# Queries from a centred W_q and a transposed x, their deviation applied while they are placed, in an attention + mixture-of-experts kernel

## The chip, the cores and the metric

The kernel runs on the 8 cores of one Trainium2 chip. Each core does one eighth of the work and none talks to another. The metric is the device time of the slowest core, in microseconds: 42.71 us for the kernel before, the median of three runs (42.67 to 42.72).

## The reference, cut to what matters

```python
# x (4, 256, 128), ctx (4, 256, 128), mask (4, 256, 256) of 0 and 1, int32; 16 heads of 8
def attention(query, ctx):                       # query = layernorm(x)
    Q, K, V = split(query @ w_q.T), split(ctx @ w_k.T), split(ctx @ w_v.T)
    scores = einsum('bhqd,bhkd->bhqk', Q, K) / sqrt(8)
    scores = where(mask == 0, -1e9, scores)
    return merge(einsum('bhqk,bhkd->bhqd', softmax(scores), V)) @ w_o.T + b_o
x = x + attention(layernorm(x), ctx)
x = x + ffn(layernorm(x))    # 32 experts, 8 chosen of 2 best groups of 4, plus a shared one
```

`layernorm` is `(x - mean) / sqrt(var + 1e-5)` over the 128 features, without gain or offset.

## The kernel before, in words

Each core takes 128 rows of x (half of one batch entry) against that entry's 256 context rows. There is one tile of everything, no outer loop over tokens. Every engine runs a list written out by hand, and semaphores join the lists; all `wait_ge` lines are in the code. An engine does its list strictly in order, so a wait holds up what stands behind it.

The front part makes the scores. SyncE issues the loads in the order x, `qpack` (identity, the 0/1 matrix `places`, W_q), mask, `vpack`, the bias rows `rows`, and the three FFN weights; ScalarE issues `kpack` (context transposed and W_k). TensorE spends the loading time on dummy products on constant ones (`keep_awake`, L327: nine, and four more behind the K product). VectorE takes mean and variance of x (L549 to L551), GpSimd raises the variance to -0.5 (L224), VectorE normalizes x (`xn`, L553), TensorE transposes it (L336), VectorE copies it out with the factor 1/sqrt(8) (L575), TensorE multiplies by W_q (L338). VectorE then spreads the 128 x 128 query block into `q_placed`, four copies of which copy t keeps only rows of head t in each group of four heads (`place_queries`, L560: two instructions of two copies each). GpSimd turns the mask into a bfloat16 `bias` of 0 or -2^100 (L227).

The 16 heads are 8 units of two heads; a unit's scores are 128 queries x 512 (two heads x 256 keys), one PSUM bank of `s_ps`, a ring of five. A bank is opened by a product of the identity with the bias (`masked`, L261), and the scores are added to it (`batch_scores`, L274): 8 products for units 0 to 3, then 8 for units 4 to 7. The ring's slots 0 to 4 are all opened ahead of the first scores.

Then each unit goes: row maximum on VectorE (`row_max`, L566), exponential on ScalarE (L482), transposition on TensorE (`turn`, L288), copy to SBUF on VectorE or ScalarE (`turned_copy`, L572 and L491), product with V (`sum_values`, L316). The second half projects, normalizes again, routes and runs the experts; the change leaves it as it is. On VectorE the statistics of `xb` (x plus the output bias; L602 and L605) stand between the units; GpSimd makes `xb` (L232) after `rows` has landed.

Of the kernel before, what the change touches and what calls it, by code (L numbers as in the profile page):

```python
# [16 lines left out]
I32 = mybir.dt.int32  # L17
ALU = mybir.AluOpType
# [3 lines left out]
P = 128  # L22
# [27 lines left out]
TAKEN = 3.0e38  # L50
WARM, FILL_COUNT = 9, 4

CTX0, WK0, KPACK = 0, S, S + P
ID0, PLACE0, WQ0, QPACK = 0, P, P + GH, P + GH + P
WV0, WO0, GW0, VPACK = 0, P, 2 * P, 2 * P + E
# [6 lines left out]

def build(nc, x, kpack, qpack, vpack, rows, mask, wgT, wuT, wdT, out):
    with ExitStack() as ctx:
        def sb(name, shape, dt=F32):
            return ctx.enter_context(nc.sbuf_tensor(name, shape, dt))
# [4 lines left out]
        def sem(name):  # L72
            return ctx.enter_context(nc.semaphore(name))
# [6 lines left out]
        row_sb = sb("row_sb", [P, D + E])  # L80
        mask_sb = sb("mask_sb", [P, S], I32)
# [61 lines left out]
        xn_ready, xnT_ps, xnT_ready = sem("xn_ready"), sem("xnT_ps"), sem("xnT_ready")  # L143
        k_ps, kT_ready = sem("k_ps"), sem("kT_ready")
# [56 lines left out]
        @block.sync  # L201
        def _(sp):
            sp.dma_start(x_sb[:, :], x).then_inc(d_x, 16)
            sp.dma_start(q_in[:, :], qpack).then_inc(d_q, 16)
            sp.dma_start(mask_sb[:, :], mask).then_inc(d_mask, 16)
            sp.dma_start(v_in[:, :], vpack).then_inc(d_v, 16)
            sp.dma_start(row_sb[:, :], rows.partition_broadcast(P)).then_inc(d_rows, 16)
            sp.dma_start(wg_sb[:, :], wgT).then_inc(d_wg, 16)
            sp.dma_start(wu_sb[:, :], wuT).then_inc(d_wu, 16)
            sp.dma_start(wd_sb[:, :, :], wdT).then_inc(d_wd, 16)  # L210
            sp.wait_ge(y_ready, 1)
            sp.dma_start(out, y_sb[:, :]).then_inc(stored, 16)
            sp.wait_ge(stored, 16)

        @block.gpsimd
        def _(pool):
            nc.gpsimd.memset(minus_half[:, :], -0.5)
            nc.gpsimd.memset(v_wide[:, :, :], 0.0)
# [40 lines left out]
        def _(pe):  # L259
            def mask_bias(place, heads):  # L260
                nc.tensor.matmul(place, identb[:, :], bias[:, :].unsqueeze(1).broadcast_to([P, heads, S]),  # L261
                                 start=True, stop=False, skip_group_check=True)

            def batch_scores(b):

                if b:
                    pe.wait_ge(q_placed_ready, 2)
                else:
                    pe.wait_ge(kT_ready, 1)
                    pe.wait_ge(q_placed_ready, 1)  # L270
                for i in range(UH):
                    for j in range(BATCH):
                        rows_of = slice(ROWS * j, ROWS * (j + 1))
                        last = nc.tensor.matmul(s_place(BATCH * b + j, i), q_placed[rows_of, UH * b + i, :], kT[rows_of, :],  # L274
                                                start=False, stop=True, skip_group_check=True)
                        if i == UH - 1:
                            last.then_inc(s_ready[j], 1)

            def masked(u):

                if u >= S_RING:
                    pe.wait_ge(p_ready, UH * (u - S_RING + 1))
                mask_bias(s_bank(u), UH)
# [186 lines left out]
        def _(act):  # L470
# [67 lines left out]
        def _(dve):  # L538
            chain = [0]

            def link(ins):
# [16 lines left out]
            def place_queries(b):  # L558
                heads = slice(UH * b, UH * (b + 1))
                nc.vector.tensor_tensor(q_placed[:, heads, :], q_place.unsqueeze(1).broadcast_to([P, UH, P]),  # L560
                                        place_rows[:, heads].unsqueeze(2).broadcast_to([P, UH, P]),
                                        ALU.mult).then_inc(q_placed_ready, 1)
# [182 lines left out]
```

## Time and profile before

| | |
|---|---|
| median of three runs | 42.71 us |
| the profiled execution | 42.95 us |
| span of its slowest core, core 1, first to last instruction | 41.1 us |
| spans of all cores | 39.9 to 41.1 us |
| PE, PEld busy | 83%, 58% of the span |
| DVE, ACT, POOL busy | 54%, 41%, 24% |
| DMA: moved, mean | 4.21 MB, 102 GB/s |
| chain that ended last | PE 56%, DVE 26%, ACT 7%, issue 5% |

### The profile page before, as it was taken

Reading aid. Unit: us, or ns where it says so; the run is one execution under the profiler, and the core shown is the slowest. Engines: PE = TensorE matmul, PEld = TensorE weight load, DVE = VectorE, ACT = ScalarE, POOL = GpSimd, SP = SyncE. Lnnn points to the kernel's source line nnn. Section 1 sums busy time; section 2 is a strip of 40 time slices with the busy share of each in tenths; the row PEclk is TensorE's granted clock in tenths of the full one; section 3 lists DMA queues with packets and bytes.
Section 4 is the critical chain, followed back from the end, with each engine's and each line's share of the span. In section 5 each row is a group of like instructions: output and inputs, shape, how many; then the busy total and the mean of one; then the engine's idle time right before and its main releaser. Section 6 shows DMA issues by size and latency. Waiting matters only on the chain.

```text
span 41.1 us, 750 instructions; the slowest of 8 cores (39.9 to 41.1 us)
## 1 busy us (share of the span) xinstructions
PE 34.1 (83%) x273; PEld 23.9 (58%) x273; DVE 22.3 (54%) x64; ACT 16.9 (41%) x53; POOL 10.0 (24%) x19
## 2 busy tenths in 40 slices
PE   2999999699929889559999979999999299499700
PEld 1332412345615266349676759899998299399500
DVE  0005220270499804999894242229898899984200
ACT  0850021000079997799874102579971043000000
POOL 4700500860000050000005005200190019990000
PEclk9999999999999999999999999999999999999999
DMA  0079829989989999600000000000000000000001
GB/s 0 0 260 223 60 37 232 314 288 373 347 279 330 330 322 356 220 17 16 0 0 0 0 0 0 0 0 16 0 8 0 0 0 0 0 0 0 0 19 44
DMA packets 1443, 4.21 MB, mean 102 GB/s; under 512 B 160, under 2 KB 1056, under 8 KB 1056
## 3 DMA queue, kind: packets, MB, share of 16 engines
q1 hardware_dynamic: 1296, 3.97, 33.6%
q10 hardware_dynamic: 144, 0.20, 1.4%
q8 instruction: 2, 0.03, 0.3%
q14 instruction: 1, 0.01, 0.1%
HBM read 4.10 MB, written 0.07 MB: 101 GB/s over the span
## 4 chain that ended last, share of the span: by engine, by line
PE 56%; DVE 26%; ACT 7%; issue 5%; DVEq 0%
PE s_ps L327 13%; PE o_ps L448 7%; PE o_ps L316 7%; ACT prob L482 7%; PE t_ps L288 5%; PE s_ps L274 5%; PE t_ps L431 5%; DVE minus_top L566 5%; DVE hid L633 4%; PE s_ps L261 4%; PE t_ps L332 3%; DVE gmask L661 3%; DVE probT L572 1%; DVE gw_sb L640 1%; PE t_ps L338 1%
## 5 line engine op out<-in xcount | busy, mean ns | idle before, releaser
L482 ACT ACTIVATE prob<-s_ps,minus_top 128x256 f32<-128x256 f32 x16 | 7.4, 482 | 5.9 <-DVE minus_top L566 5.8
L566 DVE TENSOR_REDUCE minus_top<-s_ps 128x2 f32<-128x512 f32 x8 | 5.1, 683 | 3.4 <-PE s_ps L274 3.4
L288 PE MATMUL t_ps<-q_in,prob 128*128 128x128 f32 x30 | 5.2, 288 | 1.7 <-DVE probT L572 0.9
L327 PE MATMUL s_ps<-const-bfloat16-1.0 128*32 128x512 bf16 x13 | 5.5, 594 | 0.8 <-PEq L737 0.8
L288 PEld LDWEIGHTS t_ps<-q_in,prob 128*128 128x128 f32 x30 | 3.1, 141 | 3.7 <-ACT prob L482 1.6
L448 PE MATMUL o_ps<-wd_sb,hid 128*128 128x128 f32 x34 | 4.5, 281 | 0.5 <-DVE hid L633 0.5
L407 PE MATMUL s_ps<-x2T,wg_sb 128*128 128x128 f32 x34 | 4.5, 277 | 0.0
L448 PEld LDWEIGHTS o_ps<-wd_sb,hid 128*128 128x128 f32 x34 | 4.0, 191 | 0.8 <-DVE hid L633 0.7
L407 PEld LDWEIGHTS s_ps<-x2T,wg_sb 128*128 128x128 f32 x34 | 4.1, 192 | 0.0
L254 POOL TENSOR_TENSOR gw_sb<-gate,wb 128x256 f32<-128x256 f32 (+1 forms) x3 | 3.3, 1118 | 2.9 <-ACT wb L535 2.9
L327 PEld LDWEIGHTS s_ps<-const-bfloat16-1.0 128*32 128x32 bf16 x13 | 1.6, 137 | 3.9 <-issue 3.9
L572 DVE COPY probT<-t_ps 128x512 f32<-128x512 f32 x5 | 3.4, 681 | 0.1
L482 ACT ACTIVATION_READ_ACCUMULATOR prob<-s_ps,minus_top 128x1 f32 x16 | 3.4, 213 | 0.0
L316 PE MATMUL o_ps<-probT,v_wide 128*32 128x128 f32 x64 | 3.0, 278 | 0.0
L531 ACT ACTIVATE gate<-s_ps 128x512 f32<-128x512 f32 (+2 forms) x6 | 2.6, 472 | 0.3 <-PE s_ps L407 0.3
L261 PE MATMUL s_ps<-bias,identb 128*128 128x512 bf16 x8 | 2.4, 380 | 0.4 <-ACT prob L482 0.3
L316 PEld LDWEIGHTS o_ps<-probT,v_wide 128*32 128x32 f32 x64 | 2.1, 109 | 0.6 <-issue 0.3
L431 PE MATMUL t_ps<-x1cT,wu_sb 128*128 128x128 f32 x16 | 2.2, 280 | 0.3 <-DVE x1cT L622 0.3
L633 DVE TENSOR_TENSOR hid<-gw_sb,early_wb 128x512 f32<-128x512 f32 x2 | 2.4, 1224 | 0.0
L274 PE MATMUL s_ps<-kT,q_placed 32*128 32x256 f32 x32 | 2.3, 400 | 0.0
L431 PEld LDWEIGHTS t_ps<-x1cT,wu_sb 128*128 128x128 f32 x16 | 2.0, 194 | 0.4 <-issue 0.4
L238 POOL TENSOR_SCALAR wo_centred<-v_in,wo_mean_var 128x128 f32<-128x128 f32 x1 | 0.6, 603 | 6.6 <-DVE wo_mean_var L590 6.6
(104 smaller groups left out, 43.8 us busy)
## 6 DMA issues: line engine op xcount, KB each, us to landing
wg_sb<-in_wgT SPq DMA_DIRECT2D x1, 1088.0 KB, 9.2
wu_sb<-in_wuT SPq DMA_DIRECT2D x1, 1088.0 KB, 11.9
wd_sb<-in_wdT SPq DMA_DIRECT2D x1, 1088.0 KB, 14.5
k_in<-in_kpack ACTq DMA_DIRECT2D x1, 192.0 KB, 3.1
v_in<-in_vpack SPq DMA_DIRECT2D x1, 144.0 KB, 5.7
q_in<-in_qpack SPq DMA_DIRECT2D x1, 130.0 KB, 2.9
mask_sb<-in_mask SPq DMA_DIRECT2D x1, 128.0 KB, 5.6
row_sb<-in_rows SPq DMA_DIRECT2D x1, 80.0 KB, 5.7
```

Source lines behind the costliest of these rows:

```text
L261: nc.tensor.matmul(place, identb[:, :], bias[:, :].unsqueeze(1).broadcast_to([P, heads, S]), start=True, stop=False, skip_group_check=True)
L274: last = nc.tensor.matmul(s_place(BATCH * b + j, i), q_placed[rows_of, UH * b + i, :], kT[rows_of, :], start=False, stop=True, skip_group_ ...
L288: last = nc.tensor.transpose(t_place(u, i)[:, c, :], prob[:, u, i, c * P:(c + 1) * P], ident)
L316: last = nc.tensor.matmul(o_ps[ROWS * r:ROWS * (r + 1), 0:P], v_wide[:, c, slot * P + ROWS * r:slot * P + ROWS * (r + 1)], probT[:, u, c, ...
L327: nc.tensor.matmul(bank[0:ROWS, :], ones[:, 0:ROWS], ones, start=True, stop=True, skip_group_check=True)
L407: last = nc.tensor.matmul(g_bank(k)[:, i * P:(i + 1) * P], wg_sb[:, (first + i) * P:(first + i + 1) * P], x2T[:, :], start=True, stop=True)
L431: last = nc.tensor.matmul(u_bank(k)[:, i * P:(i + 1) * P], wu_sb[:, (first + i) * P:(first + i + 1) * P], (x1cT if k in EARLY else x2T)[:, ...
L448: last = nc.tensor.matmul(o_ps[:, 0:D], hid[:, k, i * P:(i + 1) * P], wd_sb[:, first + i, :], start=(k == 0), stop=(k == NFG - 1 and i == ...
L482: nc.scalar.activation(prob[:, u, i, :], s_place(u, i), ACT.Exp, bias=minus_top[:, h:h + 1], accum_out=z[:, h:h + 1]).then_inc(p_ready, 1)
L566: nc.vector.tensor_reduce(minus_top[:, UH * u:UH * (u + 1)], s_bank(u).rearrange("q (i k) -> q i k", k=S), AX.X, ALU.max, negate=True).the ...
L572: nc.vector.tensor_copy(probT[:, u, :, :].rearrange("k c q -> k (c q)"), t_bank(u)).then_inc(pT_dve, 1)
L633: nc.vector.tensor_tensor(dst[:, k, 0:count * P].rearrange("f (i t) -> f i t", t=P), src[:, k, 0:count * P].rearrange("f (i t) -> f i t", ...
```

## The change

x comes a second time, transposed, in `qpack`, and so does the mask, as raw bits; the separate mask load is gone. `qpack` grows from 260 to 644 columns (130 to 322 KB) and stays second in SyncE's list; `rows` is now issued behind the first FFN weight. The normalized x is never built. Because centring x's features and then multiplying by W_q equals multiplying the raw x by a W_q whose columns are centred, TensorE multiplies a matrix of ones by W_q (column sums in every row), VectorE subtracts 1/128 of it from W_q (`wq_centred`), and the query product is `wq_centred` with xT. The deviation 1/sqrt(var + eps) is still missing: GpSimd makes it per row, TensorE transposes it, broadcast, into 128 x 128 (`rstdT`), ScalarE copies it out, and each of four placing instructions multiplies query block, placing column (which now holds 1/sqrt(8)) and `rstdT`. VectorE makes the bias. Seven dummies instead of nine, and none behind the K product. Slots 0, 1 and 4 of the ring are opened by the bias as before; in slots 2 and 3 the first scores open the bank and the bias is added behind them (`BIAS_LATER`), and it is that product that frees units 2 and 3 for their maxima. The statistics of `xb` move down VectorE's list.

```diff
-WARM, FILL_COUNT = 9, 4
+WARM = 7
+BIAS_LATER = (2, 3)
...
+        wq_sums_place, q_place = o_ps[:, 2 * P:3 * P], t_ps[:, 1, 0:P]
+        rstdT_place = t_ps[:, 0, S:S + P]
...
             sp.dma_start(q_in[:, :], qpack).then_inc(d_q, 16)
-            sp.dma_start(mask_sb[:, :], mask).then_inc(d_mask, 16)
             sp.dma_start(v_in[:, :], vpack).then_inc(d_v, 16)
+            sp.dma_start(wg_sb[:, :], wgT).then_inc(d_wg, 16)
             sp.dma_start(row_sb[:, :], rows.partition_broadcast(P)).then_inc(d_rows, 16)
-            sp.dma_start(wg_sb[:, :], wgT).then_inc(d_wg, 16)
...
+            nc.gpsimd.memset(all_ones[:, :], 1.0).then_inc(ones_set, 1)
...
-            pool.wait_ge(d_mask, 16)
-            nc.gpsimd.tensor_scalar(bias[:, :], mask_sb[:, :], 0.0, MASKED, ALU.is_equal,
-                                    ALU.mult).then_inc(bias_ready, 1)
...
                         last = nc.tensor.matmul(s_place(BATCH * b + j, i), q_placed[rows_of, UH * b + i, :], kT[rows_of, :],
-                                                start=False, stop=True, skip_group_check=True)
-                        if i == UH - 1:
+                                                start=(i == 0 and BATCH * b + j in BIAS_LATER), stop=(BATCH * b + j not in BIAS_LATER),
+                                                skip_group_check=True)
+                        if i == UH - 1 and BATCH * b + j not in BIAS_LATER:
                             last.then_inc(s_ready[j], 1)
...
             pe.wait_ge(d_k, 16)
             nc.tensor.matmul(k_place, wk, ctxT, start=True, stop=True).then_inc(k_ps, 1)
-            keep_awake(FILL_COUNT, m_ps)
+            pe.wait_ge(ones_set, 1)
             pe.wait_ge(d_q, 16)
-            pe.wait_ge(xn_ready, 1)
-            nc.tensor.transpose(xnT_place, xn[:, :], ident).then_inc(xnT_ps, 1)
-            pe.wait_ge(xnT_ready, 1)
-            nc.tensor.matmul(q_place, wq, xnT[:, :], start=True, stop=True).then_inc(q_ps, 1)
+            nc.tensor.matmul(wq_sums_place, all_ones[:, :], wq, start=True, stop=True).then_inc(wq_sums_ps, 1)
+            pe.wait_ge(rstd_ready, 1)
+            pe.wait_ge(kT_ready, 1)
+            nc.tensor.transpose(rstdT_place, rstd[:, :].broadcast_to([P, P]), ident).then_inc(rstdT_ps, 1)
+            pe.wait_ge(wq_centred_ready, 1)
+            nc.tensor.matmul(q_place, wq_centred[:, :], xT, start=True, stop=True).then_inc(q_ps, 1)
...
-            for u in range(S_RING):
-                masked(u)
+            masked(0)
+            masked(1)
             batch_scores(0)
+            for u in BIAS_LATER:
+                mask_bias(s_bank(u), UH, later=True).then_inc(s_ready[u], 1)
+            masked(4)
...
+            act.wait_ge(rstdT_ps, 1)
+            nc.scalar.activation(rstdT[:, :], rstdT_place, ACT.Copy).then_inc(rstdT_ready, 1)
...
-            dve.wait_ge(rstd_ready, 1)
-            nc.vector.tensor_scalar(xn[:, :], x_sb[:, :], mean_var[:, 0:1], rstd[:, :],
-                                    ALU.subtract, ALU.mult).then_inc(xn_ready, 1)
             dve.wait_ge(d_q, 16)
+            nc.vector.tensor_scalar(bias[:, :], mask_bits, 0.0, MASKED, ALU.is_equal, ALU.mult).then_inc(bias_ready, 1)
             nc.vector.tensor_copy(identb[:, :], ident).then_inc(identb_ready, 1)
+            dve.wait_ge(wq_sums_ps, 1)
+            nc.vector.scalar_tensor_tensor(out=wq_centred[:, :], in0=wq_sums_place, scalar=-1.0 / D, in1=wq,
+                                           op0=ALU.mult, op1=ALU.add).then_inc(wq_centred_ready, 1)
+            def place_queries(t):
+                nc.vector.scalar_tensor_tensor(out=q_placed[:, t, :], in0=q_place, scalar=place_rows[:, t:t + 1], in1=rstdT[:, :],
+                                               op0=ALU.mult, op1=ALU.mult).then_inc(q_placed_ready, 1)
...
-            dve.wait_ge(xnT_ps, 1)
-            nc.vector.tensor_scalar(xnT[:, :], xnT_place, QSCALE, None, ALU.mult).then_inc(xnT_ready, 1)
             dve.wait_ge(q_ps, 1)
-            place_queries(0)
-            place_queries(1)
+            dve.wait_ge(rstdT_ready, 1)
+            for t in range(GH):
+                place_queries(t)
```

TensorE's list from its start to the product that makes V, before (s_ps is the ring of scores, t_ps and o_ps other banks; the last row is the V product):

```order
L327 MATMUL s_ps<-const-bfloat16-1.0 32x512 x9
L332 MATMUL t_ps<-k_in 128x256
L327 MATMUL s_ps<-const-bfloat16-1.0 32x512 x4
L336 MATMUL t_ps<-q_in,xn 128x128
L338 MATMUL t_ps<-xnT,q_in 128x128
L261 MATMUL s_ps<-bias,identb 128x512 x5
L274 MATMUL s_ps<-kT,q_placed 128x256 x8
L348 MATMUL o_ps<-v_in,k_in 128x128 x2
```

The same stretch of the changed kernel:

```order
L330 MATMUL s_ps<-const-bfloat16-1.0 32x512 x7
L335 MATMUL t_ps<-k_in 128x256
L338 MATMUL o_ps<-q_in,all_ones 128x128
L341 MATMUL t_ps<-q_in,rstd 128x128
L343 MATMUL t_ps<-q_in,wq_centred 128x128
L263 MATMUL s_ps<-bias,identb 128x512 x2
L276 MATMUL s_ps<-kT,q_placed 128x256 x8
L263 MATMUL s_ps<-bias,identb 128x512 x3
L356 MATMUL o_ps<-v_in,k_in 128x128 x2
```

Six dummies went, one product (ones with W_q) came, and three of the five bias products now stand behind the scores.

VectorE's list from the row maxima of units 0 to 3 to the copies of units 4 and 5, before:

```order
L566 TENSOR_REDUCE minus_top<-s_ps 128x2 x4
L602 BN_STATS xb_stats<-xb 128x6
L572 COPY probT<-t_ps 128x512
L605 BN_AGGR xb_mean_var<-xb_stats 128x2
L566 TENSOR_REDUCE minus_top<-s_ps 128x2 x2
L572 COPY probT<-t_ps 128x512
L566 TENSOR_REDUCE minus_top<-s_ps 128x2
L572 COPY probT<-t_ps 128x512
L566 TENSOR_REDUCE minus_top<-s_ps 128x2
L572 COPY probT<-t_ps 128x512 x2
```

and in the changed kernel:

```order
L575 TENSOR_REDUCE minus_top<-s_ps 128x2 x4
L581 COPY probT<-t_ps 128x512
L575 TENSOR_REDUCE minus_top<-s_ps 128x2 x2
L581 COPY probT<-t_ps 128x512
L575 TENSOR_REDUCE minus_top<-s_ps 128x2
L581 COPY probT<-t_ps 128x512
L575 TENSOR_REDUCE minus_top<-s_ps 128x2
L617 BN_STATS xb_stats<-xb 128x6
L581 COPY probT<-t_ps 128x512
L620 BN_AGGR xb_mean_var<-xb_stats 128x2
L581 COPY probT<-t_ps 128x512
```

The two statistics instructions moved from around the copy of unit 0 to around the copy of unit 4, behind the last maximum.

## Rows read from the trace of the kernel before

**Rows 1.** Cores: us from first to last instruction, mean granted TensorE clock

```profile
core 0: 40.4 us, clock 1.000
core 1: 41.1 us, clock 0.998
```

**Rows 2.** Chain that ended last, core 1: start us, us, what

```profile
19.76 1.22 PE t_ps L288 x8
```

**Rows 3.** Timeline, core 1: start us, us, engine line op out<-in [idle before <-releaser]

```profile
0.76 4.00 PE L327 MATMUL s_ps<-const-bfloat16-1.0 128*32 128x512 bf16 x9 [0.76 <-PEq L737]
...
4.36 0.55 POOL L224 TENSOR_TENSOR rstd<-vareps,minus_half 128x1 f32<-128x1 f32 x1 [2.53 <-DVE vareps L551]
...
4.69 1.22 PE L332 MATMUL t_ps<-k_in 128*128 128x256 f32 x2
...
5.21 0.22 DVE L556 CAST identb<-q_in 128x128 bf16<-128x128 f32 x1
...
5.95 0.38 ACT L476 ACTIVATE kT<-t_ps 128x256 f32<-128x256 f32 x1 [3.30 <-PE t_ps L332]
...
7.25 0.33 PE L336 MATMUL t_ps<-q_in,xn 128*128 128x128 f32 x1
7.30 1.10 POOL L227 TENSOR_SCALAR bias<-mask_sb 128x256 bf16<-128x256 int32 x1 [2.40 <-DMA mask_sb<-in_mask]
7.62 0.29 DVE L575 TENSOR_SCALAR xnT<-t_ps 128x128 f32<-128x128 f32 x1 [2.19 <-PE t_ps L336]
...
7.96 0.49 PE L338 MATMUL t_ps<-xnT,q_in 128*128 128x128 f32 x2 [0.39 <-DVE xnT L575]
...
8.49 0.76 DVE L560 TENSOR_TENSOR q_placed<-t_ps,q_in 128x256 f32<-128x256 f32 x2 [0.58 <-PE t_ps L338]
...
8.55 1.24 PE L261 MATMUL s_ps<-bias,identb 128*128 128x512 bf16 x5
...
9.72 1.15 PE L274 MATMUL s_ps<-kT,q_placed 32*128 32x256 f32 x16
...
10.88 2.48 DVE L566 TENSOR_REDUCE minus_top<-s_ps 128x2 f32<-128x512 f32 x4 [1.64 <-PE s_ps L274]
```

**Rows 4.** Timeline, core 0

```profile
0.76 3.42 PE L327 MATMUL s_ps<-const-bfloat16-1.0 128*32 128x512 bf16 x9 [0.76 <-PEq L737]
...
4.12 0.70 PE L332 MATMUL t_ps<-k_in 128*128 128x256 f32 x2
...
10.21 2.48 DVE L566 TENSOR_REDUCE minus_top<-s_ps 128x2 f32<-128x512 f32 x4 [2.50 <-PE s_ps L274]
```

**Rows 5.** Timeline, core 3

```profile
10.47 2.48 DVE L566 TENSOR_REDUCE minus_top<-s_ps 128x2 f32<-128x512 f32 x4 [1.38 <-PE s_ps L274]
```

**Rows 6.** DMA issues, core 1: KB each, us from issue to landing

```profile
k_in<-in_kpack ACTq DMA_DIRECT2D x1, 192.0 KB, 3.1
...
q_in<-in_qpack SPq DMA_DIRECT2D x1, 130.0 KB, 2.9
mask_sb<-in_mask SPq DMA_DIRECT2D x1, 128.0 KB, 5.6
```

**Rows 7.** DMA issues, core 0

```profile
wg_sb<-in_wgT SPq DMA_DIRECT2D x1, 1088.0 KB, 12.1
```

**Rows 8.** Timeline, core 1: the issue of kpack and of qpack

```profile
0.72 0.40 ACTq L471 DMA_DIRECT2D k_in<-in_kpack  x1
...
1.15 0.42 SPq L204 DMA_DIRECT2D q_in<-in_qpack  x1
```

**Rows 9.** Windows, core 1: PE, PEld, DVE, ACT, POOL busy (x), PEclk, DMA share, GB/s

```profile
3.00:3.50 0.50, 0.50 (x3) 0.15 (x2) 0.00 (x0) 0.00 (x0) 0.00 (x0) 1.00 1.13 341
...
4.00:4.50 0.50, 0.50 (x2) 0.00 (x0) 0.17 (x2) 0.00 (x0) 0.14 (x1) 1.00 1.53 50
```

**Rows 10.** Timeline of VectorE, core 1, middle

```profile
13.28 0.28 DVE L602 BATCH_NORM_STATS2 xb_stats<-xb 128x6 f32<-128x128 f32 x1
...
19.59 1.48 DVE L572 COPY probT<-t_ps 128x512 f32<-128x512 f32 x2
```

More of the change, by code:

```diff
@@ L50 @@
 TAKEN = 3.0e38
-WARM, FILL_COUNT = 9, 4
+WARM = 7
+BIAS_LATER = (2, 3)
 CTX0, WK0, KPACK = 0, S, S + P
-ID0, PLACE0, WQ0, QPACK = 0, P, P + GH, P + GH + P
+XT0, WQ0, ID0, PLACE0, MASK0, QPACK = 0, P, 2 * P, 3 * P, 3 * P + GH, 3 * P + GH + S
 WV0, WO0, GW0, VPACK = 0, P, 2 * P, 2 * P + E
@@ L61, in head_at, with build @@
     return GH * (u % BATCH) + UH * (u // BATCH) + i
-def build(nc, x, kpack, qpack, vpack, rows, mask, wgT, wuT, wdT, out):
+def build(nc, x, kpack, qpack, vpack, rows, wgT, wuT, wdT, out):
     with ExitStack() as ctx:
@@ L80, in build @@
         row_sb = sb("row_sb", [P, D + E])
-        mask_sb = sb("mask_sb", [P, S], I32)
         wg_sb = sb("wg_sb", [P, FF])
@@ L86, in build @@
         ident = q_in[:, ID0:ID0 + P]
+        xT = q_in[:, XT0:XT0 + P]
+        mask_bits = q_in[:, MASK0:MASK0 + S].bitcast(I32)
         place_rows = q_in[:, PLACE0:PLACE0 + GH]
@@ L99, in build @@
         rstd = sb("rstd", [P, 1])
-        xn, xnT, xb = sb("xn", [P, D]), sb("xnT", [P, P]), sb("xb", [P, D])
+        xb = sb("xb", [P, D])
+        all_ones, wq_centred = sb("all_ones", [P, P]), sb("wq_centred", [P, P])
+        rstdT = sb("rstdT", [P, P])
         kT = sb("kT", [P, S])
@@ L136, in build @@
         d_v = sem("loaded_v")
-        d_rows, d_mask = sem("loaded_rows"), sem("loaded_mask")
+        d_rows = sem("loaded_rows")
         d_wg, d_wu, d_wd = sem("loaded_wg"), sem("loaded_wu"), sem("loaded_wd")
-        pool_set = sem("pool_set")
+        ones_set, pool_set = sem("ones_set"), sem("pool_set")
         identb_ready, bias_ready, xb_ready = sem("identb_ready"), sem("bias_ready"), sem("xb_ready")
@@ L142, in build @@
         var_ready, vareps2_ready, rstd_ready = sem("var_ready"), sem("vareps2_ready"), sem("rstd_ready")
-        xn_ready, xnT_ps, xnT_ready = sem("xn_ready"), sem("xnT_ps"), sem("xnT_ready")
+        wq_sums_ps, wq_centred_ready = sem("wq_sums_ps"), sem("wq_centred_ready")
+        rstdT_ps, rstdT_ready = sem("rstdT_ps"), sem("rstdT_ready")
         k_ps, kT_ready = sem("k_ps"), sem("kT_ready")
@@ L170, in build @@
         k_place, v_place = t_ps[:, 0, 0:S], o_ps[:, 0:KC * P]
-        xnT_place, q_place = t_ps[:, 1, 0:P], t_ps[:, 1, P:2 * P]
+        wq_sums_place, q_place = o_ps[:, 2 * P:3 * P], t_ps[:, 1, 0:P]
+        rstdT_place = t_ps[:, 0, S:S + P]
         def g_bank(k):
@@ L259, in _, with mask_bias @@
         def _(pe):
-            def mask_bias(place, heads):
-                nc.tensor.matmul(place, identb[:, :], bias[:, :].unsqueeze(1).broadcast_to([P, heads, S]),
-                                 start=True, stop=False, skip_group_check=True)
+            def mask_bias(place, heads, later=False):
+                return nc.tensor.matmul(place, identb[:, :], bias[:, :].unsqueeze(1).broadcast_to([P, heads, S]),
+                                        start=not later, stop=later, skip_group_check=True)
             def batch_scores(b):
                 if b:
-                    pe.wait_ge(q_placed_ready, 2)
+                    pe.wait_ge(q_placed_ready, GH)
                 else:
                     pe.wait_ge(kT_ready, 1)
-                    pe.wait_ge(q_placed_ready, 1)
+                    pe.wait_ge(q_placed_ready, UH)
                 for i in range(UH):
@@ L551, in _ @@
             nc.vector.tensor_scalar(vareps[:, :], mean_var[:, 1:2], EPS, None, ALU.add).then_inc(var_ready, 1)
-            dve.wait_ge(rstd_ready, 1)
-            nc.vector.tensor_scalar(xn[:, :], x_sb[:, :], mean_var[:, 0:1], rstd[:, :],
-                                    ALU.subtract, ALU.mult).then_inc(xn_ready, 1)
             dve.wait_ge(d_q, 16)
+            nc.vector.tensor_scalar(bias[:, :], mask_bits, 0.0, MASKED, ALU.is_equal, ALU.mult).then_inc(bias_ready, 1)
             nc.vector.tensor_copy(identb[:, :], ident).then_inc(identb_ready, 1)
[L558 to L562, printed above, removed]
+            dve.wait_ge(wq_sums_ps, 1)
[4 more added lines that the diff above has]
+                                               op0=ALU.mult, op1=ALU.mult).then_inc(q_placed_ready, 1)
             def row_max(u):
@@ L600, in _ @@
             row_max(3)
-            dve.wait_ge(xb_ready, 1)
-            nc.vector.bn_stats(xb_stats[:, :], xb[:, :]).then_inc(xb_stats_ready, 1)
             turned_copy(0)
-            dve.wait_ge(xb_stats_ready, 1)
-            nc.vector.bn_aggr(xb_mean_var[:, :], xb_stats[:, :]).then_inc(xb_mean_ready, 1)
             row_max(4)
@@ L611, in _ @@
             row_max(7)
+            dve.wait_ge(xb_ready, 1)
+            nc.vector.bn_stats(xb_stats[:, :], xb[:, :]).then_inc(xb_stats_ready, 1)
             turned_copy(4)
+            dve.wait_ge(xb_stats_ready, 1)
+            nc.vector.bn_aggr(xb_mean_var[:, :], xb_stats[:, :]).then_inc(xb_mean_ready, 1)
             turned_copy(5)
@@ L717 @@
     place_of_row = np.arange(P) % ROWS // DK
-    places = (place_of_row[:, None] == np.arange(GH)[None, :]).astype(np.float32)
+    places = QSCALE * (place_of_row[:, None] == np.arange(GH)[None, :]).astype(np.float32)
     shared = {
-        "qpack": np.concatenate([np.eye(P, dtype=np.float32), places, a["L0_xattn_w_q"].T], 1),
         "vpack": np.concatenate([values, out_rows, a["L0_ffn_gate_w"].T], 1),
@@ L733 @@
             "kpack": np.concatenate([a["ctx_1024"][b].T, a["L0_xattn_w_k"].T], 1),
-            "mask": a["mask_BxSxS2_ik0"][b, q],
+            "qpack": np.concatenate([a["x"][b, q].T, a["L0_xattn_w_q"].T, np.eye(P, dtype=np.float32), places,
+                                     np.ascontiguousarray(a["mask_BxSxS2_ik0"][b, q], dtype=np.int32).view(np.float32)], 1),
         } | shared
@@ L737 @@
     nc = bacc.Bacc("TRN2", target_bir_lowering=False, num_devices=1)
-    names = ("x", "kpack", "qpack", "vpack", "rows", "mask", "wgT", "wuT", "wdT")
+    names = ("x", "kpack", "qpack", "vpack", "rows", "wgT", "wuT", "wdT")
     args = [nc.dram_tensor(f"in_{n}", maps[0][f"in_{n}"].shape, mybir.dt.from_np(maps[0][f"in_{n}"].dtype),
```

## The prediction

> **What bounds the kernel now.** I read four views, from the outside in. The list of cores first: the slowest core sets the time, and it is core 1 with 41.1 us against 40.4 on core 0 [rows 1]. Then the timeline of these cores up to the first row maximum (L566). It starts at 10.88 us on core 1 and at 10.21 on core 0 [rows 3, 4]. From there to the end it is 41.1 - 10.88 = 30.2 us on core 1 and 40.4 - 10.21 = 30.2 on core 0: what the cores differ in lies wholly ahead of that instruction. So the kernel is a front part whose length varies and a fixed rest of 30.2 us. I forecast the front part of the slowest core.
>
> Third, what ends the waits in the front part. On core 1 the mask lands last: GpSimd waited for it until 7.30, worked 1.10 us on the bias, and the five bias products start at 8.55 [rows 3]. The queries were ready no earlier than 8.49 either, since the chain of normalizing, transposing (7.25), copying out (7.62) and multiplying (7.96) is nearly as long [rows 3]. From the start of the bias products it is 9.72 - 8.55 = 1.17 to the first scores and 10.88 - 9.72 = 1.16 more to the first maximum. Core 3 reaches the maximum at 10.47 [rows 5], where the queries' chain decides and the mask does not. So there are two nearly equal limits, and removing one alone would be worth about 0.4 us.
>
> Fourth, TensorE's clock. The clock column says 1.0 on both cores [rows 1], but equal instructions tell more: the nine dummies take 4.00 us on core 1 and 3.42 on core 0, the K product 1.22 and 0.70 [rows 3, 4]. 512 columns in some 0.43 us is 1.2 GHz. Core 0 reached 2.4 GHz within its dummies; core 1 was still at 1.2 GHz in the K product, after a nearly unbroken row of dummies, and its query product of 0.49 at 7.96 ran at 2.4. By the column the engine is at full clock at once; the durations overrule it.
>
> **The change part by part.** I build the front of a core that is still at 1.2 GHz, as core 1 is, because that is where the slowest core will be.
>
> Loads. The K pack lands at 0.72 + 3.1 = 3.8 and the old Q pack at 1.15 + 2.9 = 4.05 [rows 6, 8]. The new one is 322 KB instead of 130. At the 341 GB/s of the window 3.0 to 3.5 [rows 9], 192 KB more is 0.58 us: lower bound 4.6 us. The other bound is the mask, third in SyncE's queue, whose last byte stood 258 KB behind x where that of the new pack stands 322 KB behind it: 5.6 us to landing, at 7.2 [rows 3, 6]. Between the two, at 4.0 to 4.5, the rate was 50 GB/s [rows 9]. Whether the larger pack is caught by that slump is the largest unknown. I take 5.0: the Q pack is second in the queue, as before, and what stalled were the transfers behind it; the nearer row is its own.
>
> K product. Seven dummies at 4.00 / 9 = 0.44 end at 0.76 + 3.1 = 3.9, where nine and the pause behind them led to 4.69. So K starts 0.8 earlier and ends at 3.9 + 1.22 = 5.1; kT follows 5.95 + 0.38 - 4.69 = 1.64 behind the start [rows 3], at 5.5.
>
> Sums of W_q. One product of the shape of the query product, 0.49 at 2.4 GHz [rows 3]; at 1.2 I scale as K did, 0.49 x 1.22 / 0.70 = 0.85. It starts behind K at 5.1 and ends at 6.0. VectorE meanwhile does bias and identity: the cast takes 0.22 [rows 3]; for 128 x 256 the bounds are 0.22 and GpSimd's 1.10; the nearest row is one placing instruction on 128 x 256, about 0.38 (0.76 for two), and I take 0.4. Together 0.6 from 5.0, hidden behind the product. If it were 1.1 it would end at 6.3 and cost 0.3. `wq_centred`, 128 x 128 out of PSUM like L575, 0.29: 6.3. `rstd` is ready at 4.36 + 0.55 = 4.9, its transposition (0.33, as L336) stands between the two products, and ScalarE's copy, at most the 0.38 of kT, is done by about 6.7: hidden behind the query product.
>
> Query product at 1.2 GHz: 0.85, so 7.2. Placing: four instructions of 128 x 128. Bounds for one: half of a 128 x 256 one, 0.19, and 0.29 [rows 3]; I take 0.25, two before the first scores: 7.7. The bias products of units 0 and 1 stand ahead of the scores. At 1.2 GHz two cost 0.86 from about 7.0, so 7.9, and the scores start at 8.0. At 2.4 they would start at 7.7.
>
> Scores to first maximum: 1.16 at 2.4 GHz. At 1.2 GHz between that and double; scaling as K gives 2.0. So the first maximum at 10.0 instead of 10.88: -0.9 against this execution. Three bias products behind the scores are not on the path: those of units 2 and 3 cost VectorE nothing as long as they end within the 1.24 us of the first two maxima (2.48 for four, [rows 3]); two are 0.43 to 0.86. The third and the V product only delay the transposition of unit 0, which waits for two exponentials anyway.
>
> VectorE's list. The statistics of `xb` leave a place in which VectorE waited for TensorE anyway (gain nothing) and go between the last maximum and the copy of unit 4, where its instructions follow without a gap and the transpositions of units 5 and 6 stand on the chain [rows 2, 10]. The first takes 0.28, the second less; they overlap their neighbours by some 0.08, so +0.2 to +0.45; I take +0.25.
>
> `rows` now lands behind the first FFN weight, which on core 0 lands 12.1 us after its issue at about 3 [rows 7], at 15; VectorE needs `xb` at 19.6 minus the gain. Hidden; without that cover each us late would be one on the path.
>
> Sum: -0.9 + 0.25 = -0.65 against core 1's 41.1, so 40.45 + 1.85 = 42.3 for the profiled execution. That stood 0.24 above the median (its mask was unusually late). The runs' median of 42.71 means a first maximum near 10.64. The new limit is not tied to the mask, so a typical slowest core gains 10.64 - 10.0 = 0.64, less 0.25: -0.4, 42.3. I have added upper values at several steps (products at 1.2 GHz to their full latency, though a product that follows another hides part of it: about 0.2 at each of two), so I put the forecast at **42.0 us**, 0.7 below.
>
> A rule of the Trainium skill speaks against this change: TensorE: Matmul & The Clock Gate, "What's actually happening", says that the default state is throttled and that activity releases the throttle. By that rule the dummies that go were doing work; the durations of core 0 and core 1 agree that the clock rises only after a run of products. By it, more cores than before would be at 1.2 GHz in the scores, which is the assumption that my sum makes; if the rule did not hold, the sum would be the 40.9 of the next part.
>
> **The rivals.**
> *All cores at 2.4 GHz by then.* For it: core 0 had risen before its ninth dummy [rows 4], with fewer products than core 1 needed. Against it: core 1, and in the new list TensorE waits for loads, VectorE and ScalarE instead of running four dummies. Then 0.36 goes at each of the two products, 0.3 at the bias products, 0.8 at the scores: -1.3 at least off 42.2, 40.9.
>
> *The pack lands as the mask did; this is the slower side.* Landing L decides all: from L, sums 0.85, centring 0.33, query 0.9, placing 0.5, scores 2.0 at 1.2 GHz make L + 4.6; at 2.4 GHz L + 0.5 + 0.3 + 0.5 + 0.5 + 0.06 + 1.16 = L + 3.1. Against core 1's 10.88, less the 0.25 of the statistics, that decides from L = 6.0 at 1.2 GHz (7.5 at 2.4). With L = 6.7 at 1.2 GHz the maximum is at 11.3, +0.65 to a typical 10.64, +0.25: 43.6. At 2.4 GHz 42.2 or less. For it: its 322 KB reach further than the 258 KB of the old second and third load together, and by 4.0 the slump was there [rows 9]. Against: the old second load landed on core 1 after 2.9 us, ahead of the slump, and only the one behind it came late [rows 6].
>
> *The merge gains nothing:* landing at 5.8 or so and the 1.2 GHz products eat the shorter chain, first maximum at 10.4: 42.7.
>
> **How the numbers follow.** Forecast (41.5 to 42.5, the slowest core at 1.2 GHz): 0.42. All at 2.4: 0.20. No gain: 0.14, half of it within 0.2%. Late pack: 0.24, of which a sixth at 2.4 GHz is still faster. A measurement of this kernel can tell 0.2% (0.09 us) from no change. Faster 0.42 + 0.20 + 0.03 + 0.04 = 0.69, same 0.08, slower 0.23. The range of 8 in 10 reaches from 40.8, which holds the 2.4 GHz case, to 43.3, within the late case.
>
> **What the changed profile would show.** K product at 3.9 on every core. The Q pack's landing: 4.6 to 5.4 confirms, above 6.0 refutes. The W_q sums at 0.5 or 0.85 tell the clock of that core, the scores' stretch 1.16 or 2.0 as well. First maximum of the slowest core 9.6 to 10.3. From there to the end 30.2 + 0.25, if the statistics cost what I say; 30.2 if they are hidden. I am wrong if the pack stalls, or if placing or the bias on VectorE takes twice what I took.

## The result: 1.4% slower

The changed kernel takes 43.50 us, the median of 12 runs (42.94 to 44.09), against 42.69 us before (12 runs, 42.49 to 42.76): a ratio of 1.0138, interval 1.0098 to 1.0179. This ratio, like those below, leaves out executions in which one half of the chip ran slow or that took over 1.5% more than the fastest of their kernel, so it is smaller than that of the two medians (1.019). The forecast was 42.0 us and faster. The spread has grown with the median: 1.15 us between the lowest and highest run, where it was 0.27.

The list of cores of the changed kernel's profiled execution (43.47 us) says most of it:

```profile
core 0: 39.4 us, clock 1.000
core 1: 41.6 us, clock 1.000
core 2: 41.6 us, clock 1.000
core 3: 40.0 us, clock 1.000
core 4: 38.9 us, clock 1.000
core 5: 41.7 us, clock 1.000
core 6: 38.5 us, clock 1.000
core 7: 41.4 us, clock 0.959
```

The fastest core needs 38.5 us, the slowest 41.7; in the profiled execution before they took 39.9 to 41.1. The same program, on equal amounts of data, ends 3.2 us apart. The metric takes the slowest.

Now the front part of the fastest and the slowest core. First core 6 of the changed kernel, its timeline (start us, us, engine, line, operation, idle time before it and what ended it):

```profile
4.23 0.70 PE L335 MATMUL t_ps<-k_in 128*128 128x256 f32 x2 [0.33 <-DMA k_in<-in_kpack]
4.45 0.29 DVE L563 TENSOR_SCALAR bias<-q_in 128x256 bf16<-128x256 int32 x1 [0.45 <-DMA q_in<-in_qpack]
...
4.77 0.38 PE L338 MATMUL o_ps<-q_in,all_ones 128*128 128x128 f32 x2
...
5.63 0.40 PE L343 MATMUL t_ps<-q_in,wq_centred 128*128 128x128 f32 x2
...
6.23 1.13 DVE L570 SCALAR_TENSOR_TENSOR q_placed<-t_ps,q_in,rstdT 128x128 f32<-128x128 f32 x4 [0.75 <-ACT rstdT L486]
6.99 1.15 PE L276 MATMUL s_ps<-kT,q_placed 32*128 32x256 f32 x16 [0.53 <-DVE q_placed L570]
...
8.12 2.48 DVE L575 TENSOR_REDUCE minus_top<-s_ps 128x2 f32<-128x512 f32 x4 [0.76 <-PE s_ps L276]
```

And core 5, the same instructions:

```profile
4.46 1.22 PE L335 MATMUL t_ps<-k_in 128*128 128x256 f32 x2 [0.56 <-DMA k_in<-in_kpack]
...
6.31 0.29 DVE L563 TENSOR_SCALAR bias<-q_in 128x256 bf16<-128x256 int32 x1 [1.82 <-DMA q_in<-in_qpack]
6.42 0.77 PE L338 MATMUL o_ps<-q_in,all_ones 128*128 128x128 f32 x2 [0.73 <-DMA q_in<-in_qpack]
...
7.57 0.80 PE L343 MATMUL t_ps<-q_in,wq_centred 128*128 128x128 f32 x2 [0.17 <-DVE wq_centred L566]
8.16 1.06 PE L263 MATMUL s_ps<-bias,identb 128*128 128x512 bf16 x2
8.40 1.13 DVE L570 SCALAR_TENSOR_TENSOR q_placed<-t_ps,q_in,rstdT 128x128 f32<-128x128 f32 x4 [0.89 <-PE t_ps L343]
9.16 2.09 PE L276 MATMUL s_ps<-kT,q_placed 32*128 32x256 f32 x16
...
11.26 2.48 DVE L575 TENSOR_REDUCE minus_top<-s_ps 128x2 f32<-128x512 f32 x4 [1.73 <-PE s_ps L276]
```

Two things differ. The Q pack lands 1.8 us later on core 5 (its first reader starts at 6.31, on core 6 at 4.45), and its products are at half the clock: the query product takes 0.80 for 0.40, the scores 2.09 for 1.15. As in the prediction, these durations tell TensorE's two levels apart, 1.2 and 2.4 GHz; a core "rises" when it goes from the first to the second, and "falls" when it goes back. The first maximum comes at 11.26, where core 1 had it at 10.88 before [rows 3]. Behind it lie 41.7 - 11.26 = 30.4 us, and 38.5 - 8.12 = 30.4 on core 6, where it was 30.2. So the slowest core lost 0.38 in front and 0.2 behind.

Two other cores of the same execution separate the two things. Core 3 is at 1.2 GHz like core 5, but its pack is there early:

```profile
4.54 0.29 DVE L563 TENSOR_SCALAR bias<-q_in 128x256 bf16<-128x256 int32 x1 [0.26 <-DMA q_in<-in_qpack]
...
7.51 2.09 PE L276 MATMUL s_ps<-kT,q_placed 32*128 32x256 f32 x16
...
9.61 2.48 DVE L575 TENSOR_REDUCE minus_top<-s_ps 128x2 f32<-128x512 f32 x4 [1.72 <-PE s_ps L276]
```

It reaches the maximum 1.65 us before core 5 and ends at 40.0 us. Core 0 is at 2.4 GHz from the sums on and reads its pack at 5.68; from there to the maximum (9.05) it needs 3.37 us, where core 5 needs 4.95. So a late pack costs up to 1.65 us, the low clock 1.58, and the slowest core pays both.

Core 7 shows how a core that had risen falls back. Its K product took 0.70 us, 2.4 GHz. Then TensorE waited 1.58 us for the pack:

```profile
4.26 0.70 PE L335 MATMUL t_ps<-k_in 128*128 128x256 f32 x2 [0.35 <-DMA k_in<-in_kpack]
...
6.54 0.46 PE L338 MATMUL o_ps<-q_in,all_ones 128*128 128x128 f32 x2 [1.58 <-DMA q_in<-in_qpack]
...
7.96 1.06 PE L263 MATMUL s_ps<-bias,identb 128*128 128x512 bf16 x2
```

Its windows (length, PE, PEld, DVE, ACT, POOL busy, granted clock, DMA share, GB/s) show the granted clock behind the five busy times: 1.00 at first, then 0.50, which is 1.2 GHz, for the bias products and, until 10.5, the scores:

```profile
6.00:7.00 1.00, 0.46 (x3) 0.36 (x3) 0.43 (x2) 0.00 (x0) 0.00 (x0) 1.00 1.13 345
7.50:8.50 1.00, 1.00 (x4) 0.55 (x4) 0.30 (x2) 0.00 (x0) 0.00 (x0) 0.50 0.91 325
```

On cores that had not risen the column says 1.00 all the same: on core 5 it is 1.00 from 9.5 to 10.5 us, in the middle of the scores that take 2.09. It shows a fall, not a rise that did not come; the durations show both.

The page of before had no DMA in its chain of waits. The changed one has it second to TensorE and VectorE:

```profile
PE 37%; DVE 32%; DMA 12%; ACT 7%; issue 5%; SPq 1%; DVEq 0%
DMA q_in<-in_qpack 12%; DVE minus_top L575 8%; PE s_ps L276 7%; PE o_ps L456 7%; ACT prob L492 7%; PE t_ps L439 5%; DVE hid L641 4%; DVE probT L581 4%; PE o_ps L319 4%; PE s_ps L263 3%; DVE gmask L669 3%; PE t_ps L291 2%; PE t_ps L343 2%; PE o_ps L338 2%; DVE gw_sb L648 1%
```

### The profile page after: what moved, and what is told of

Same layout as the page of the kernel before. It is cut to its first block, busy times and chain, and to the rows that moved or that the text cites. A ratio compares the mean times of both kernels' runs of the same rounds, so it can differ in the third digit from the quotient of the medians.

```text
span 41.7 us, 746 instructions; the slowest of 8 cores (38.5 to 41.7 us)
## 1 busy us (share of the span) xinstructions
PE 34.2 (82%) x269; PEld 24.4 (59%) x269; DVE 22.5 (54%) x66; ACT 17.2 (41%) x54; POOL 9.0 (22%) x19
## 4 chain that ended last, share of the span: by engine, by line
PE 37%; DVE 32%; DMA 12%; ACT 7%; issue 5%; SPq 1%; DVEq 0%
DMA q_in<-in_qpack 12%; DVE minus_top L575 8%; PE s_ps L276 7%; PE o_ps L456 7%; ACT prob L492 7%; PE t_ps L439 5%; DVE hid L641 4%; DVE probT L581 4%; PE o_ps L319 4%; PE s_ps L263 3%; DVE gmask L669 3%; PE t_ps L291 2%; PE t_ps L343 2%; PE o_ps L338 2%; DVE gw_sb L648 1%
## 5 line engine op out<-in xcount | busy, mean ns | idle before, releaser
L330 PE MATMUL s_ps<-const-bfloat16-1.0 128*32 128x512 bf16 x7 | 3.1, 624 | 0.8 <-PEq L745 0.8
L263 PE MATMUL s_ps<-bias,identb 128*128 128x512 bf16 x8 | 3.4, 497 | 0.3 <-ACT prob L492 0.3
L276 PE MATMUL s_ps<-kT,q_placed 32*128 32x256 f32 x32 | 3.2, 533 | 0.0
L276 PEld LDWEIGHTS s_ps<-kT,q_placed 32*128 32x128 f32 x32 | 2.0, 251 | 1.2 <-issue 1.1
L234 POOL TENSOR_TENSOR xb<-x_sb,row_sb 128x128 f32<-128x128 f32 x1 | 0.5, 457 | 8.9 <-DMA row_sb<-in_rows 8.9
## 6 DMA issues: line engine op xcount, KB each, us to landing
row_sb<-in_rows SPq DMA_DIRECT2D x1, 80.0 KB, 11.4
```

The source lines that it names most:

```text
L263: return nc.tensor.matmul(place, identb[:, :], bias[:, :].unsqueeze(1).broadcast_to([P, heads, S]), start=not later, stop=later, skip_grou ...
```

## Experiments, first round: which part costs what

Two theories. Clock: the gain goes into products at 1.2 GHz, because six dummies are gone. Landing: it goes into the later Q pack.

**Dummies back.**

```diff
-WARM = 7
+WARM, FILL_COUNT = 9, 4
             nc.tensor.matmul(k_place, wk, ctxT, start=True, stop=True).then_inc(k_ps, 1)
+            keep_awake(FILL_COUNT, m_ps)
```

> The changed kernel with the dummies of the one before (nine, and four behind the K product), nothing else. Clock theory (the lost gain is TensorE at 1.2 GHz in the front part): every core is at 2.4 GHz by the W_q sums, the scores' stretch is 1.15 us on all cores, the first maximum of the slowest core falls from 11.26 to 9.5 to 10.2 us, time 41.8 to 42.5. Landing theory (the larger Q pack comes too late, 6.2 to 6.4 us on half the cores): the time stays within 0.3 us of the changed kernel, 43.2 to 43.7.

Measured: 42.65 us (10 runs) against 42.59, ratio 1.0006 (0.9974 to 1.0038). All eight cores have scores at 2.4 GHz and lie between 39.9 and 40.6 us. The six dummies are worth 0.85 us in this kernel by the medians (43.50 - 42.65; 1.3% by the ratios), and for what is left of the change no gain or loss is measured. The slowest core is core 3:

```profile
5.84 1.09 PE L330 MATMUL s_ps<-const-bfloat16-1.0 128*32 128x512 bf16 x4
6.65 0.29 DVE L564 TENSOR_SCALAR bias<-q_in 128x256 bf16<-128x256 int32 x1 [1.95 <-DMA q_in<-in_qpack]
6.86 0.49 PE L339 MATMUL o_ps<-q_in,all_ones 128*128 128x128 f32 x2
...
10.15 2.49 DVE L576 TENSOR_REDUCE minus_top<-s_ps 128x2 f32<-128x512 f32 x4 [0.76 <-PE s_ps L276]
```

The pack lands later still than on core 5 above (6.65 for 6.31), yet the maximum comes 1.1 us earlier. A late landing alone does not make the core as slow.

**The kernel before, without these dummies** (`WARM, FILL_COUNT = 7, 0`).

> The kernel before with seven dummies and none behind the K product, nothing else. Clock theory: some cores are at 1.2 GHz in the five bias products and the scores, which cost 1.1 and 0.8 us more there: slowest core's first maximum 11.7 to 12.5, time 43.7 to 44.5. Landing theory: no Q pack or mask comes later than before, so 42.6 to 42.8.

Measured: 44.25 us, ratio 1.0417 (1.0364 to 1.0471). Core 5, the slowest, with 42.3 us:

```profile
7.75 2.29 PE L261 MATMUL s_ps<-bias,identb 128*128 128x512 bf16 x5 [0.88 <-POOL bias L227]
9.97 2.09 PE L274 MATMUL s_ps<-kT,q_placed 32*128 32x256 f32 x16
...
12.08 1.89 DVE L566 TENSOR_REDUCE minus_top<-s_ps 128x2 f32<-128x512 f32 x3 [4.41 <-PE s_ps L274]
```

2.29 for 1.24 and 2.09 for 1.15 [rows 3]: the clock theory's numbers, with the old loads. That taking these dummies out costs time through the clock is shown in both kernels. It costs more in this one, 1.7 us (44.25 - 42.59): five bias products stand ahead of the scores here, not two, and take 1.05 us more.

**Statistics and `rows` at their old places.**

```diff
+            sp.dma_start(row_sb[:, :], rows.partition_broadcast(P)).then_inc(d_rows, 16)
             sp.dma_start(wg_sb[:, :], wgT).then_inc(d_wg, 16)
...
             row_max(3)
+            dve.wait_ge(xb_ready, 1)
+            nc.vector.bn_stats(xb_stats[:, :], xb[:, :]).then_inc(xb_stats_ready, 1)
             turned_copy(0)
+            dve.wait_ge(xb_stats_ready, 1)
+            nc.vector.bn_aggr(xb_mean_var[:, :], xb_stats[:, :]).then_inc(xb_mean_ready, 1)
...
```

> The changed kernel with the statistics of xb at their old place on VectorE and rows again ahead of the first FFN weight. If these two instructions between the copies of units 3 and 5 are what makes the rest longer, first maximum to the end goes from 30.4 back to 30.2 us on every core; if it is something else, it stays at 30.4. The time of a single run says little.

Measured: first maximum to the end is 30.2 us on every core, for instance core 3, 8.41 and 38.6, or core 1, 11.26 and 41.5. So these two instructions cost 0.2 us where they stand. `rows` was moved back in the same run, but it is not the cause: on the changed kernel's core 5 it landed 11.4 us after its issue at 2.55, at 14.0, and the statistics that need it start at 19.96 without a wait. On that core one sees the two instructions between copies that follow without a gap:

```profile
19.36 0.68 DVE L575 TENSOR_REDUCE minus_top<-s_ps 128x2 f32<-128x512 f32 x1
19.96 0.28 DVE L617 BATCH_NORM_STATS2 xb_stats<-xb 128x6 f32<-128x128 f32 x1
20.16 0.67 DVE L581 COPY probT<-t_ps 128x512 f32<-128x512 f32 x1
20.75 0.17 DVE L620 BATCH_NORM_AGGREGATE xb_mean_var<-xb_stats 128x2 f32<-128x6 f32 x1
20.84 0.66 DVE L581 COPY probT<-t_ps 128x512 f32<-128x512 f32 x1
```

From one start to the next the first takes 0.20 and the second 0.09. The kernel was executed once (43.26 us), so its time says little.

**Mask apart again.** The mask is a load of its own behind `qpack` (now 194 KB), its bias is made behind the four placing instructions, and `BIAS_LATER = (0, 1, 2, 3)`.

> The changed kernel with the mask as a load of its own, third in SyncE's queue (Q pack 194 KB), the bias made by VectorE behind the placing, and the bias products of units 0 to 3 all behind the first scores. Landing theory: the Q pack lands at 4.3 to 4.8 on all cores, and although the clock is as in the changed kernel the slowest core reaches the first maximum at 9.8 to 10.2: time 42.1 to 42.6. Clock theory: an earlier pack helps only by the idle time it removes; 42.8 to 43.3.

Measured: 43.09 us, ratio 1.0115 (1.0073 to 1.0158), in the range of the clock theory. The packs are there at 4.0 to 5.3 on all cores, but core 7, the slowest, is at 1.2 GHz throughout and reaches its first maximum at 10.48:

```profile
7.81 2.09 PE L278 MATMUL s_ps<-kT,q_placed 32*128 32x256 f32 x16 [0.79 <-DVE q_placed L569]
...
9.83 2.31 PE L265 MATMUL s_ps<-bias,identb 128*128 128x512 bf16 x5
10.48 2.48 DVE L574 TENSOR_REDUCE minus_top<-s_ps 128x2 f32<-128x512 f32 x4 [2.09 <-PE s_ps L265]
```

This does not show that the landing matters less than the clock, because the run changed a second thing. Core 7's scores start 1.35 us before core 5's in the changed kernel (9.16), but the maximum now waits for a bias product behind the scores, 2.67 us after their start instead of 2.10, and from there to the end it is 30.7 instead of 30.4. So of 1.35 us gained only 0.5 are left at the end (41.2 for 41.7). What weighs the landing is cores 3 and 5 of the changed kernel, alike but for it: 1.65 us.

## Second round: where the dummies must stand

**Nine ahead of the K product, none behind it.**

> The changed kernel with nine dummies ahead of the K product and none behind it. If the two dummies ahead are what keeps the clock, the time comes to 42.4 to 42.8, as with all six back (42.65). If those behind the K product are, which cover the wait for the Q pack, some cores are at 1.2 GHz in the scores still, and the later K product costs nothing more: 43.2 to 43.8.

Measured: 42.99 us, four runs from 41.75 to 43.65, against 42.62; too scattered for a ratio, but its profile tells. Six cores are at 2.4 GHz in the scores and end at 39.1 to 40.1 us; cores 0 and 3, which waited 0.70 and 0.49 us behind the K product for the pack, end at 40.8 and 41.2, with scores at 1.2 GHz at least in part. Cores 1 and 7 waited 0.85 and 0.53 and stayed at 2.4, so such a pause is a risk and not a sure fall.

**Seven ahead, four behind.**

> The changed kernel with seven dummies ahead of the K product and four behind it. If those behind it keep the clock, every core is at 2.4 GHz by the W_q sums and TensorE is free 0.8 us earlier than with nine and four: slowest first maximum 9.4 to 9.9, bound by the Q pack's landing (up to 6.6), time 42.0 to 42.5. If those ahead matter as much, 43.0 to 43.6.

Measured: 43.72 us, ratio 1.0269 (1.0203 to 1.0335), slower than with no dummies behind at all. Neither expectation had that. Core 7, the slowest in the profiled execution (44.6 us, the longest of the four):

```profile
4.56 1.22 PE L335 MATMUL t_ps<-k_in 128*128 128x256 f32 x2 [0.65 <-DMA k_in<-in_kpack]
5.71 1.89 PE L330 MATMUL s_ps<-const-bfloat16-1.0 128*32 128x512 bf16 x4
...
7.52 0.80 PE L339 MATMUL o_ps<-q_in,all_ones 128*128 128x128 f32 x2
```

The seven end at 3.9, the K pack comes at 4.5, and the core does not rise before its scores are done. The four then run at 1.2 GHz, take 1.89 us instead of 1.04, and stand ahead of the sums, whose pack had landed at 6.06. A dummy that does not lift the clock costs its own time. Cores 0 and 3 have the same 1.89 and 0.80 but rose ahead of the scores (1.15) and end at 41.6; the slowest cores of the other three executions end at 41.8 or 41.9.

**Filled in three places, mask apart or packed.** Seven ahead; behind the K product, behind the transposed deviation and behind the query product 3, 1 and 3 (mask apart, all four bias products late) or 4, 1 and 1 (mask packed); statistics and `rows` back in both.

> Mask as a third load (Q pack 194 KB), all four bias products behind the scores, statistics of xb and rows at their old places, seven dummies ahead of the K product, and in TensorE's waits three behind it, one behind the transposed deviation, three behind the query product. If clock and landing are the two causes, both are gone: Q pack by 5.2, slowest first maximum 8.9 to 9.5, rest 30.2, time 41.0 to 41.6. If the landing does not matter once the clock is kept, the same as the next kernel within 0.2.

> The changed kernel (mask in the Q pack) with the statistics of xb and rows at their old places, seven dummies ahead of the K product, four behind it, one behind the transposed deviation and one behind the query product. Clock kept, pack still landing at up to 6.6: slowest first maximum 9.4 to 9.9, rest 30.2, time 41.8 to 42.3.

Measured: 43.54 us, ratio 1.0243 (1.0175 to 1.0311), and 43.30 us (four runs, 42.12 to 43.93). Both far off what I expected, and for one reason: two and four cores respectively were still at 1.2 GHz in the dummies and the sums, five of the six also in the query product, and end at 41.8 to 42.1, although their scores ran at 2.4; the others end at 39.4 to 40.4. In the three profiles with seven dummies ahead and some behind, each of the nine slow cores had its K product at 4.33 or later, a pause of 0.4 us or more ahead of it. Five cores with such a pause rose all the same, and all ten cores with a shorter one or none were at 2.4 GHz by the query product. Two more dummies ahead of the K product took the changed kernel from 43.50 to 42.99, in four scattered runs; the seven behind it did not help (43.54, where the kernel with the mask apart and none behind took 43.09).

## Third round: both pauses covered

The first kernel: mask apart, bias made behind the centring, bias products as in the changed kernel, statistics and `rows` back, and

```diff
-WARM = 7
+WARM = 9
             nc.tensor.matmul(k_place, wk, ctxT, start=True, stop=True).then_inc(k_ps, 1)
+            keep_awake(2, m_ps)
...
             nc.tensor.transpose(rstdT_place, rstd[:, :].broadcast_to([P, P]), ident).then_inc(rstdT_ps, 1)
+            keep_awake(1, m_ps)
```

> Mask as a third load (Q pack 194 KB), bias made behind the centring, bias products as in the changed kernel, statistics of xb and rows at their old places; nine dummies ahead of the K product, two behind it, one behind the transposed deviation. Pause theory (TensorE must not pause ahead of and behind the K product; the place of the dummies decides, not their number): no core at 1.2 GHz in the scores, W_q sums start by 6.6, slowest first maximum 9.5 to 9.8, rest 30.2, time 41.5 to 41.9. Count theory (eleven dummies or more in all are wanted ahead of the sums): some cores at 1.2 GHz, 42.5 to 43.5.

Measured: **41.92 us** (6 runs, 41.66 to 42.09) against 42.54, ratio 0.9828 (0.9786 to 0.9869). It beats both kernels. The cores end at 39.1 to 39.9 us, the rest is 30.2 to 30.4. Twelve dummies in all do here what fourteen, with seven ahead, did not, so their place counts more than their number (the two kernels differ in the place of the bias products too). Core 2, the slowest:

```profile
4.69 1.22 PE L337 MATMUL t_ps<-k_in 128*128 128x256 f32 x2
5.84 0.61 PE L332 MATMUL s_ps<-const-bfloat16-1.0 128*32 128x512 bf16 x2
6.38 0.49 PE L341 MATMUL o_ps<-q_in,all_ones 128*128 128x128 f32 x2
...
9.67 2.48 DVE L580 TENSOR_REDUCE minus_top<-s_ps 128x2 f32<-128x512 f32 x4 [0.76 <-PE s_ps L278]
```

This core's K product was still at 1.2 GHz, as core 1's before [rows 3]; no pause follows, and the sums are at 2.4.

> As the first kernel of this list with ten dummies ahead of the K product. If the K pack lands after 4.7 on some core in some runs, the tenth dummy covers that pause and the highest times come down; the median rises by at most 0.2: 41.6 to 42.1. If nine cover all, plainly 0.2 to 0.4 slower than nine.

Measured: 42.18 us (four runs, 42.16 to 42.23), ratio 0.9896 (0.9854 to 0.9939). Slower by the tenth dummy, as expected if nine cover the K pack's landing. They do so on nearly every core: of the 32 cores profiled with nine ahead and some behind, three show a pause ahead of the K product, of 0.32 us at most.

> The changed kernel with all six dummies back and the statistics of xb and rows at their old places. If the two effects add up, the time is that of the kernel with the dummies back (42.65) less 0.2: 42.4 to 42.5, 0.2 to 0.5% under the kernel before, with every core at 2.4 GHz by 6.9 us and the rest at 30.2.

Measured: 42.49 us (12 runs, one of them at 43.62, the others at 42.25 to 42.55), ratio 0.9958 (0.9932 to 0.9984). The two effects add up.

> As the first kernel of this list with nine dummies ahead of the K product and four behind it, none elsewhere, so it differs from the second kernel of this list in the mask's load alone. Landing theory: the Q pack by 5.3 instead of up to 6.6 makes it faster by 0.2 to 0.4. If the dummies behind the K product, which end at 6.3 to 7.1, cover the later landing too, it is the same as that kernel within 0.1: 42.3 to 42.5.

Measured: 42.41 us, ratio 0.9953 (0.9922 to 0.9984): the same as the packed one. With four dummies behind the K product TensorE is busy until 7.17 on the slowest core, and no pack is later than that:

```profile
5.85 1.39 PE L332 MATMUL s_ps<-const-bfloat16-1.0 128*32 128x512 bf16 x4
7.17 0.49 PE L341 MATMUL o_ps<-q_in,all_ones 128*128 128x128 f32 x2
```

So the smaller pack is worth nothing under four dummies, and what separates 42.41 from 41.92 is the place of the dummies: two fewer ahead of the sums, one more where TensorE waits for VectorE. In the five profiles with nine or ten dummies ahead and two or more behind, all forty cores have their scores at 2.4 GHz.

## Why the prediction was wrong

By its own steps:

- *The slowest core will be at 1.2 GHz in the scores*: held, and was the right core to build: five cores of eight had their scores at 1.2 GHz, before none. The sizes were nearly right: products of 0.80 and 0.77 for the 0.85 I scaled, the first scores to the first maximum 2.10 for 2.0. The rival with all cores at 2.4 GHz lists terms that add up to 1.8, not to the 1.3 it puts; the runs have 1.58 (4.95 - 3.37).
- *I take 5.0 for the landing*: this step failed. It was 6.3 on core 5 and 6.2 to 6.4 on four cores of eight, 4.4 to 5.7 on the others. I picked the nearer row and argued from the order of the queue; for a metric that takes the slowest of eight, the late one of two outcomes was the one to put in. Core 3 shows that this step decides: at 1.2 GHz with the pack at 4.54 it has its first maximum at 9.61, inside the 9.6 to 10.3 foretold, and with the 1.8 us around the span (43.47 - 41.7) its 40.0 make 41.8, near the forecast. I had priced the late case, L + 4.6, and gave it 0.24. Measured is 11.26 - 6.31 = 4.95. That its 43.6 lies so near the measured 43.50 is in part luck: it took the pack at 6.7, too late by 0.4, and was short by 0.35 behind it.
- *Two placing instructions, 0.5*: 0.76 from the first placing to the scores (8.40 to 9.16). It is the placing and not the bias products at 1.2 GHz: core 6, at 2.4 GHz, has the same 0.76 (6.23 to 6.99), and its scores wait for `q_placed`. One instruction takes 0.28 (1.13 for four), and some 0.2 lie between the end of the second and the scores. Together with the scores, this is what L + 4.6 lacked.
- *Statistics +0.25*: measured 0.2. *K starts 0.8 earlier*: only where the K pack was there. Two cores start at 3.84, core 5 at 4.46, after a pause, where before it was 4.69 at the latest, right behind the dummies. The K pack landed 0.5 us later in the median beside the larger Q pack (below); that they share the DMA engines is my reading, which no run separates. I left that out.
- *0.2 at each of two products off for upper values*: unfounded, they were 0.05 and 0.08 shorter. The sum said 42.3, the forecast 42.0.
- The chance that all cores run at 2.4 GHz (0.20) and the forecast's 0.42 treated the cores as one. With eight cores, each with its own chance of a late pack and of a low clock, a run without any is rare: of 12 runs none was under 42.9.
- Bias on VectorE: 0.29, I took 0.4; hidden, as said. `rows` behind the first FFN weight: hidden.

The sum of the parts by the medians: dummies +0.85 us, statistics +0.2, measured in all +0.8. That leaves about -0.2 for the new query path and the mask in the pack together; this is a remainder, which no run measured by itself. The first term holds both things: without the dummies cores are at the low clock, and nothing covers the late pack.

## What to carry to other kernels

These are readings of this one kernel. When the metric is the slowest of several cores, add up the front part with the late value of each step that varies between cores, and count how many cores draw; a median of one core's rows is not a forecast. Dummy products are part of the critical path twice over: they buy the clock only if they close the pauses, above all the one ahead of the first real product, and each one beyond that costs its own time. Before removing them, look for products whose duration doubles on some cores.

## What the runs showed of the hardware

Landing against size is uneven. For the second load of SyncE's queue, issued at 1.15, from issue to landing over all cores profiled: 130 KB 2.7 to 3.5 us, median 3.0 (16 cores); 194 KB 2.9 to 5.1, median 3.6 (40 cores); 322 KB 3.3 to 5.5, median 4.6 (56 cores). In the changed kernel the issues of core 6 and then core 5 (KB, us to landing):

```profile
q_in<-in_qpack SPq DMA_DIRECT2D x1, 322.0 KB, 3.3
```

```profile
q_in<-in_qpack SPq DMA_DIRECT2D x1, 322.0 KB, 5.1
```

The same cores took 3.0 and 3.2 us for 130 KB before, so 192 KB more cost 0.3 us on one and 1.9 us on the other; my 0.58 came from the rate of the best window. The K pack, unchanged in size and on another queue, was there at 3.7 in the median beside 130 KB (16 cores) and at 4.2 beside 322 (56 cores). What makes a pack late on one core and not on the next stays open: no run here separates it from what the other cores load at that moment.

Before TensorE fell on core 7, in the first part of its query product at about 7.5 us, it had waited 1.58 us for the pack, worked from 6.54 to 7.10 and waited 0.27 again. Why some cores with a pause rise and others don't is also open.
